# Expert stage: the low part of the turned y made by GpSimd from ScalarE's full copy

### What is the reference?

```python
x = x + xattn(layernorm(x), ctx, W_q, W_k, W_v, W_o)          # x: (8, 512, 256), 16 heads
h = layernorm(x)
def encoder_layer(h, ...):                                     # one expert
    o = softmax(q @ k.T / sqrt(16)) @ v                        # 16 heads of 16
    y = layernorm(h + o @ ow.T + ob) * n1w + n1b
    ff = relu(y @ l1w.T + l1b) @ l2w.T + l2b                   # 256 -> 1024 -> 256
    return layernorm(y + ff) * n2w + n2b
x = x + sum over the 2 chosen experts e of  weight[b, e] * encoder_layer_e(h[b])
```

### Which lines change?

ScalarE makes a second, full copy of each turned half into buffer 0 of `qk32`, which is free between the queries and keys of two iterations, and this copy frees the bank. GpSimd subtracts the high part from the full copy, in place of VectorE from the bank. TensorE's hidden layer waits for a semaphore of its own, `y1T_low`; ScalarE's second copy waits until the last low part has been read from the buffer, and VectorE's first write of queries in an iteration waits for that too.

```diff
-TURN_Y_LOW = {15: (0,), 20: (1,)}
...
+        y1T = qk32[:, 0, :]
...
+        y1T_low = sem("y1T_low")
...  (hidden_chunks, TensorE)
                 if q == 0:
-                    pe.wait_ge(slot_taken[bank_of(TURN_Y + half)], slot_count(i, TURN_Y + half))
+                    pe.wait_ge(y1T_low, (i - 1) * (T // 2) + (half + 1))
...  (turned_y_high, ScalarE)
                 act.copy(act_parts[:, 0, :, 2 * k * P:(2 * k + 2) * P],
                          bank[:].rearrange("p (c n) -> p c n", c=C)).then_inc(y1T_high, 1)
+                if due((i - 1) * (T // 2) + k):
+                    act.wait_ge(y1T_low, (i - 1) * (T // 2) + k)
+                act.wait_ge(qk_low, min((i + 2) * 4, PAIRS * 4))
+                act.copy(y1T[:], bank[:]).then_inc(slot_taken[bank_of(TURN_Y + k)], 1)
...  (GpSimd)
+            def y1T_low_part(i, k):
+                pool.wait_ge(slot_taken[bank_of(TURN_Y + k)], slot_count(i, TURN_Y + k))
+                pool.tensor_tensor(act_parts[:, 1, :, 2 * k * P:(2 * k + 2) * P], y1T[:].rearrange("p (c n) -> p c n", c=C),
+                                   act_parts[:, 0, :, 2 * k * P:(2 * k + 2) * P].bitcast(F32),
+                                   ALU.subtract).then_inc(y1T_low, 1)
...  (GpSimd's iteration; the same in its main for the last pair)
                     for t in range(3):
                         inverse_root(i - 1, t)
+                    y1T_low_part(i, 0)
                     add_lin2_bias(i, 0)
                     add_lin2_bias(i, 1)
                     hid_low_part(i, 0)
                     inverse_root(i - 1, 3)
                     hid_low_part(i, 1)
                     hid_low_part(i, 2)
+                    y1T_low_part(i, 1)
                     add_lin2_bias(i, 2)
...  (full_qk, VectorE)
+                if u == 0 and due((i - 1) * (T // 2)):
+                    dve.wait_ge(y1T_low, (i - 1) * (T // 2))
...  (VectorE)
-            def y1T_low_part(i, k):
-                dve.wait_ge(y1T_high, (i - 1) * (T // 2) + (k + 1))
-                bank = slot(i, TURN_Y + k)
-                dve.tensor_tensor(act_parts[:, 1, :, 2 * k * P:(2 * k + 2) * P], bank[:].rearrange("p (c n) -> p c n", c=C),
-                                  act_parts[:, 0, :, 2 * k * P:(2 * k + 2) * P].bitcast(F32),
-                                  ALU.subtract).then_inc(slot_taken[bank_of(TURN_Y + k)], 1)
...  (of_last_pair, VectorE)
-                for k in TURN_Y_LOW.get(s, ()):
-                    y1T_low_part(i, k)
```

More of the change, by code:

```diff
@@ L1461, in main @@
                     inverse_root(PAIRS - 1, t)
+                y1T_low_part(PAIRS, 0)
                 add_lin2_bias(PAIRS, 0)
@@ L1467, in main @@
                 hid_low_part(PAIRS, 2)
+                y1T_low_part(PAIRS, 1)
                 add_lin2_bias(PAIRS, 2)
```

### What did one profiled run look like?

How to read it: one execution, slowest core, us unless ns; L and a number is a source line. 1 busy time by engine, 2 the same in 40 slices (tenths; PEclk the granted TensorE clock), 3 DMA queues, 4 the chain that set the end, 5 groups by cost and what they waited for, 6 DMA issues and landing times.

```text
span 1887.9 us, 29135 instructions
## 1 busy us (share of the span) xinstructions
PE 1693.7 (90%) x10064; PEld 1007.1 (53%) x10064; DVE 1310.7 (69%) x2262; ACT 996.2 (53%) x1540; POOL 635.3 (34%) x596
## 2 busy tenths in 40 slices
PE   6888888878799998999999999999999999999877
PEld 2455555554246465555556464646555564646346
DVE  0577777766567877767776868777777768687734
ACT  3343344323456565556656565665656665656552
POOL 0245444451023324233333233332333332323234
PEclk9999999987789999999999999999999999999897
DMA  3244444665555766566575656575656757554531
GB/s 82 76 165 167 178 164 164 208 154 143 116 139 137 179 143 166 122 163 149 135 171 142 159 138 158 137 192 130 159 139 146 168 143 165 138 139 90 169 103 40
DMA packets 152743, 272.59 MB, mean 144 GB/s; under 512 B 24868, under 2 KB 63908, under 8 KB 150436
## 3 DMA queue, kind: packets, MB, share of 16 engines
q1 hardware_dynamic: 152612, 270.90, 55.5%
HBM read 164.41 MB, written 46.66 MB: 112 GB/s over the span
## 4 chain that ended last, share of the span: by engine, by line
PE 45%; DVE 16%; DMA 13%; issue 12%; ACT 6%; POOL 5%; SPq 2%; POOLq 0%; ACTq 0%; DVEq 0%
PE b_shared L1217 10%; DMA z_turned<-o_raw 8%; PE b_shared L1201 7%; PE b_st L1148 7%; PE b_o L1163 6%; DVE neg_max L1516 5%; PE b_max L1126 5%; DMA stack<-shift 3%; ACT prob_b L1350 2%; POOL w_parts L440 2%; PE b_shared L1176 2%; PE a_bank L229 2%; DMA z_scratch<-rz_turned 1%; PE b_shared L1100 1%; DVE r L1523 1%
## 5 line engine op out<-in xcount | busy, mean ns | idle before, releaser
L1516 DVE TENSOR_REDUCE neg_max<-b_max 128x2 f32<-128x1024 f32 x507 | 620.5, 1224 | 294.7 <-PE b_max L1126 290.2
L1350 ACT ACTIVATE prob_b<-b_st 128x1024 f32<-128x1024 f32 x512 | 526.2, 1028 | 474.4 <-PE b_st L1148 473.0
L1148 PE MATMUL b_st<-stack 49*128 49x512 f32 x1024 | 262.2, 508 | 23.7 <-DMA stack<-shift 13.9
L1163 PE MATMUL b_o<-prob_b,v_aug 128*32 128x512 f32 x2048 | 280.4, 620 | 0.1
L1400 POOL TENSOR_TENSOR rstd_b<-var_eps_b,minus_half 128x1 f32<-128x1 f32 x128 | 91.2, 713 | 559.2 <-DVE var_eps_b L1522 559.2
L1126 PE MATMUL b_max<-stack 48*128 48x512 f32 x1014 | 232.7, 454 | 43.2 <-DVE neg_max L1516 37.7
L1148 PEld LDWEIGHTS b_st<-stack 49*128 49x128 f32 x1024 | 98.7, 188 | 240.7 <-ACT prob_b L1350 111.0
L1393 POOL TENSOR_TENSOR hid_parts<-hid_full,hid_parts 128x512 fp32r<-128x512 f32 x128 | 168.9, 1320 | 153.3 <-ACT hid_full L1334 153.3
L1217 PE MATMUL b_shared<-w,hid_parts 128*128 128x256 f32 x1536 | 202.3, 286 | 5.8 <-DVE act_parts L1547 4.9
L1217 PEld LDWEIGHTS b_shared<-w,hid_parts 128*128 128x128 f32 x1536 | 188.7, 191 | 23.3 <-issue 22.0
L1126 PEld LDWEIGHTS b_max<-stack 48*128 48x128 f32 x1014 | 99.1, 191 | 102.4 <-DVE neg_max L1516 81.7
(11 more groups left out here) (125 smaller groups left out, 2100.8 us busy)
## 6 DMA issues: line engine op xcount, KB each, us to landing
stack<-qk_parts SPq DMA_DIRECT2D x384, 128.0 KB, 5.6
w_a<-w_scratch SPq DMA_DIRECT2D x32, 1024.0 KB, 5.7
w<-w_scratch SPq DMA_DIRECT2D x64, 512.0 KB, 5.3
w_scratch<-w_parts SPq DMA_DIRECT2D x48, 512.0 KB, 3.8
w_b<-w_scratch SPq DMA_DIRECT2D x16, 1024.0 KB, 7.1
w_full<-in_w_all SPq DMA_DIRECT2D x48, 256.0 KB, 3.9
rows<-in_rows SPq DMA_DIRECT2D x16, 768.0 KB, 5.2
x2T_scratch<-x2T_parts_a SPq DMA_DIRECT2D x8, 1024.0 KB, 3.9
```

The costliest lines, as they stand in the source:

```text
L1148: last = pe.matmul(st_banks[:, k, :], k_stack[stack_rows(h, 1), h // 2, kc * P:(kc + 1) * P], q_stack[stack_rows(h, 1), h // 2, :], start= ...
L1163: last = pe.matmul(o_bank[32 * j:32 * j + 32, :], v_aug[:, odd, kc, first:first + VW], prob[:, (s - 1 + j // 2) % RING, j % 2, :], start=( ...
L1350: act.activation(prob[:, s % RING, :, :].rearrange("p n q -> p (n q)"), st_banks[:].rearrange("p n q -> p (n q)"), ACT.Exp).then_inc(prob_ ...
L1516: dve.tensor_reduce(neg_max[:, g, qc, half:HG:2], max_banks_of(n, m)[:], X, ALU.max, negate=True).then_inc(max_done, 1)
```

### How fast was the old version?

| what | before |
|---|---|
| time, median of 3 runs | 1888.11 us (1884.09 to 1895.07) |
| the profiled execution: its own time, its span | 1889.59 us, 1887.9 us |
| mean granted TensorE clock | 0.962 |
| TensorE matmuls busy | 1693.7 us (90%) |
| VectorE busy | 1310.7 us (69%) |
| ScalarE busy | 996.2 us (53%) |
| GpSimd busy | 635.3 us (34%) |

### What happened to the run time?

Run time stayed within half a per cent, down by 0.49%.

The changed kernel took 1877.41 us (median) against 1886.92 us for the kernel before, run beside it: ratio 0.9951, 95% interval 0.9937 to 0.9964. By the means of the runs, 1877.60 against 1886.91 us, that is 9.3 us or 0.49% less; one run of the kernel before, of 4084.18 us, is left out of them.

A forecast was written before the change was run, and what follows sets the result against it. TensorE was taken to bound the expert stage. About 2 us at the first half and 4.9 at the second, less 1 to 2 in the tail, gave a gain of 5 to 6 us: 1882 us, range 1871 to 1891.

The forecast's parts named there:

- direction: Whole kernel: a gain, to 1882 us; faster by over 0.5% 0.31, within 0.5% 0.58, slower by over 0.5% 0.11.
- The stall moves and does not go: First half: projection 3 loses its 1.07 us stall, but the hidden layer waits for a longer chain, ending near 1089.8.
- 0.1 to 0.2 us a pair left at the first half: Hidden layer's start, near 1089.8 against 1089.92 before: 0.1 to 0.2 us a pair, about 2 us in 15 pairs.
- 4.9 us at the second half: Second matrix: ScalarE frees the bank ahead of VectorE's old end, so its wait for the bank goes, 4.9 us.
- 1 to 2 us lost in the tail: Tail, without attention to cover the longer chain: gives back 1 to 2 us.
- The clock: After the stall: a larger gain needs the slow TensorE clock there to vanish; no size given.

### Why was the prediction right in its direction and wrong in some of its parts?

The prediction was 1882 us, 6 us less than before, in a range of 1871 to 1891. Measured were 1877.41 us and 9.3 us less. Its direction held, the size was two thirds of the measured one, and its parts fared as follows.

**The cause.** The kernel goes through pairs of a batch item and one of its experts, 15 of them with attention beside them, and in each TensorE transposes y in two halves (the first and the second turn). It became 9.3 us faster because TensorE comes through the part behind the second turn 0.46 us sooner in each pair, and through the part behind the first 0.17 us sooner, and because its clock no longer falls behind the stall at the first half. Behind the second turn ScalarE's copy now frees the PSUM bank 2.33 us after the turn, and VectorE's subtraction used to free it after 3.19. The mean granted clock rose from 0.965 to 0.968, worth 2 to 4 us of the 9.3. With the first half alone changed the kernel took 1880.75 us (ratio 0.9964, 0.9948 to 0.9980). With the second alone it took 1885.37 us (0.9985, 0.9967 to 1.0003, which is not clear of no change). Two kernels with the second half alone lie 4.3 us under the kernel before in the mean of 24 runs, with a standard error of 1.4 us. With both halves the ratio was 0.9951. At equal clock, by a line through the runs of time against clock, the first half alone was 2.4 us faster than the kernel before, the second 5.6 and both 7.6: within the noise the halves add up.

**The stall moves and does not go: right.** The prediction said that VectorE's queue held the taking of projection tile 2 behind the low part of the turned half, that projection tile 3 would start without a stall once the low part had left that queue, and that the hidden layer would then wait for the longer chain through ScalarE and GpSimd. VectorE took tile 2 2.1 us sooner (1.4 were predicted), before the first turn was done. Projection 3 came 1.22 us after the first turn in place of 2.36, its waits for VectorE fell from 21.5 to 3.8 us, and the hidden layer's new waits are 16.6 us.

**0.1 to 0.2 us a pair left at the first half: right size, wrong place.** The hidden layer was to start that much sooner, and with it 2 us were to be gained in 15 pairs. At full clock it starts 3.19 us after the first turn, and did at 3.18, so by this start nothing was gained. The pair that the estimate was taken from had the slow clock, and its projection 3 was longer for that reason (1.23 us, where it takes 0.98 at full clock). That these 2 us came near the 2.6 us measured was luck: the gain of 0.17 us a pair (12.00 against 12.17 us between the two turns) appears two and three steps behind it.

**4.9 us at the second half: the mechanism right, its local size too small.** This was the wait of the feed-forward's second matrix for VectorE's low part, which held its bank. The next scores came 0.46 us sooner in each pair (4.47 us after the second turn and not 4.93), 6.9 us in 15 pairs; the waits had shown 0.33 us of that in each pair. When VectorE, in place of GpSimd, subtracted from ScalarE's copy, the second matrix still started 2.80 us after the turn and not 3.34: it is the bank, not the relief of VectorE. But the part that counted in the end was less: step 22 of an iteration's 32, just behind, grew by 0.20 us on the mean, 3 us in 15 iterations. In the profile 3 of 14 iterations grew by 0.8 to 1.2 us there, and the others did not. VectorE waits there for a transfer of the softmax sums, and TensorE waits for the softmax maxima behind it in VectorE's queue. The prediction had no such term. When only the order of VectorE's queue was changed, which gained most ahead of this step, 0.82 us a step were given back.

**1 to 2 us lost in the tail: wrong.** The last pair, without attention beside it, was to lose by the longer chain. From its first turn to the start of the last matmul took 32.96 us before and 33.00 after.

**The clock: this is the term of the sum that was missed.** The prediction named the slow TensorE clock as what a larger gain would need to be rid of, and put nothing for it in the sum. In the profiled execution of before, 6 of 15 pairs took 13.33 to 13.40 us between the turns and not 12.17; after, none did. One such pair, before (stretch, us, TensorE busy and matmuls, granted clock, DMA share, GB/s):

```profile
824.00:826.00 2.00, 1.11 (x8) 1.00 0.27 11
826.00:830.00 4.00, 3.82 (x20) 0.57 1.00 308
```

TensorE stands idle for nearly half of the first stretch, and has the low clock in the next, when it is busy almost throughout. Six such stretches account for the difference in clock between the two profiles. Added up from windows of 1 us, each weighed by what it lacks of the full clock, 72.5 us were lost before and 62.7 after, and 10.2 of the 72.5 lie behind the six stalls. That the stall's place decides how often this comes, and not chance or the engines used, was shown by runs: with the stall left before projection 3 the mean clock stayed at 0.964 to 0.965 in three kernels, two of which had ScalarE's copy; with it moved behind projection 3, or removed by VectorE's order alone, it was 0.968 to 0.969 in three kernels, one of which moved no work to another engine. The idle time after the move is nearly as long (0.98 us against 1.07), but 2.2 us of matmuls now lie between it and the idle time ahead of the turn (0.75 us), where before there were 1.3 us. Whether this spacing is what keeps the clock up was not tried.

The Trainium skill (TensorE: Matmul & The Clock Gate, What's actually happening) says that the low clock is the default and that recent activity releases it, and that the number of slow matmuls differs from run to run of one kernel. The traces agree with the first: with the stall in its old place 6, 3 and 0 of 15 pairs were slow in the profiles of three kernels, and in each slow pair the low clock came behind the idle time. The second fits the 30 runs of the kernel before, whose mean granted clock went from 0.959 to 0.972; the slow matmuls of each run were not counted.

**GpSimd is the slower engine for this.** Its low part took 1281 ns (mean of 32) where VectorE's took 687. After (group of instructions, then busy us and mean ns of one):

```profile
L1409 POOL TENSOR_TENSOR act_parts<-qk,act_parts 128x512 fp32r<-128x512 f32 x32 | 41.0, 1281 | 0.4 <-ACT qk L1318 0.4
```

and before:

```profile
L1547 DVE TENSOR_TENSOR act_parts<-b_shared,act_parts 128x512 fp32r<-128x512 f32 x32 | 22.0, 687 | 24.5 <-ACT act_parts L1312 24.5
```

The Trainium skill (GPSIMD Engine Reference, Engine selection) puts two-input elementwise work at about twice VectorE's time there, and says that GpSimd has no access to PSUM. The ratio here is 1.9; no run here gave GpSimd an operand in PSUM. The longer chain, of ScalarE's second copy and this subtraction, is what gave the first half's gain back: with VectorE keeping the low part and only taking projection tile 2 ahead of it, the hidden layer started 2.32 us after the turn and not 3.19, and the ratio was 0.9936 (0.9915 to 0.9957) for two entries of its queue exchanged.

**What stays open.** The change's two local gains come to 9.5 us less 3 us given back, and the clock adds 2 to 4; that makes 8.5 to 10.5 us, and 9.3 were measured. But the local gains and the 3 us come from one profile each, and the split between order and clock rests on a line fitted through runs: the change and the single halves were run beside different runs of the kernel before, which lie 2.5 us apart in the mean. VectorE's exchanged order for the first half together with ScalarE's copy for the second was not run.

### What carries over to other kernels?

When an engine's queue holds a buffer's release behind work that waits for something else, look first whether the two can change places: here this gave as much as the move to other engines (ratio 0.9936 against 0.9951, with intervals that overlap), without its longer chain. A stall that only moves can still gain, if the engine ran at a lower clock behind it; so compare the same instructions' durations and the granted clock, not only the waits. A local gain is to be followed to the next wait on a transfer (here that of the softmax sums, a few steps on), since part of it can be given back there.

### What did the runs show of the hardware that was not expected?

About 1 us of idle time of TensorE cost as much again behind it: 12 matmuls that take 1.67 us took 2.76 us, at a granted clock of 0.53. With nearly the same idle time (0.98 us) one step later, behind the projection's last tile, it fell there in none of the 15 pairs of either of two profiles, of the change and of its first half alone. Within one kernel the granted clock explains most of the spread of the runs: in the 30 runs of the kernel before, time and mean granted clock go together with a correlation of -0.86.
